# Expert softmaxes of all groups inside self-attention's turns, their weights kept in SBUF

## The diff under test

Self-attention's turns now carry, one to four groups behind, the whole of the experts' preparation: norm, logits (the transposed logits are matmuls of their own now, not transposes), both softmaxes and the transposes of their weights. xrT, combT and disp have a place for each of the 16 groups; the scratch of the softmaxes lies in buffers of cross-attention. The token norm is taken from one mean and variance in place of a layer norm followed by a sum of squares. On engines: ScalarE copies the transposed weights where VectorE did, GpSimd does the last multiplication of the dispatch softmax, and VectorE reads the logits from PSUM. The expert layer begins when the weights of all groups are there, and keeps hidden rows, Gelu, combine and projection; its ring has a sixth bank. VectorE's functions comb_max, disp_max, disp_differences, disp_sum and disp_rec hold the same operations as before. The diff is cut: removed lines of the expert turns, and moved functions, are left out.

```diff
-        xrT = sb("xrT", [P, 2, P])
-        c_nmax, c_sum, c_rec = sb("c_nmax", [P, 1]), sb("c_sum", [P, 1]), sb("c_rec_sb", [P, 2, 1])
-        comb = sb("comb", [P, SLOTS])
-        combT = sb("combT", [P, 2, NK, P])
+        xrT = sb("xrT", [P, G, P])
+        c_nmax, c_sum, c_rec = sb("c_nmax", [P, 1]), sb("c_sum", [P, G]), sb("c_rec_sb", [P, G])
+        combT = sb("combT", [P, G, SLOTS])
+        disp = sb("disp", [P, G, SLOTS])
...
+        QKB, DB, VB, XB, LB, OB, PB = bank[1], bank[2], bank[3], KVB, bank[5], bank[6], bank[7]
...
+            def turn_tokens(g):
+                pe.wait_ge(s["m_xr"], g + 1)
+                up_to(pe, "ln_xnT", TURNS[2 - 1] + G, TURNS[1] + g + 3)
+                at_least(pe, "m_xrT", g)
+                pe.transpose(XB[:, 0:P], xr[:], ident[:]).then_inc(s["m_xrT_mm"], 1)
...
+            def logits_T(g):
+                if isinstance(g, int) and g == 0:
+                    pe.wait_ge(s["f_wmean"], 2)
+                pe.wait_ge(s["m_xrT"], g + 1)
+                at_least(pe, "m_dT", g - 1)
+                at_least(pe, "m_dsub", g)
+                for k in range(NK):
+                    mm = pe.matmul(DB[:, k * P:(k + 1) * P], seT[:, k * P:(k + 1) * P], of_group(xrT, g), start=True, stop=True)
+                mm.then_inc(s["m_lgT_mm"], 1)
...
+            def body(g, par, near):
+                if near(1, 1):
+                    project(g + 1)
+                if near(-1):
+                    project_out(g - 1)
+                if near(-3):
+                    turn_comb(g - 3)
+                if near(-4):
+                    turn_disp(g - 4)
+                if near(-2):
+                    logits(g - 2)
+                if near(1, 1):
+                    project_v(g + 1)
+                if near(-2):
+                    logits_T(g - 2)
+                if near(0):
+                    turn_probs(g)
+                if near(-1):
+                    turn_tokens(g - 1)
+                if near(1):
+                    scores(g + 1)
+                if near(2, 2):
+                    turn_x(g + 2)
+                if near(0):
+                    values(g, par)
...
+            def body(g, par, near):
+                if near(0):
+                    probs_copy(g)
+                if near(-1):
+                    tokens_copy(g - 1)
+                if near(2, 2):
+                    norm_T(g + 2)
+                if near(0):
+                    values_copy(g)
+                if near(1):
+                    exps(g + 1)
+                if near(-2):
+                    comb_exp(g - 2)
+                if near(1, 1):
+                    value_blocks(g + 1, 1 - par)
+                if near(-2):
+                    comb_copy(g - 2)
+                if near(-2):
+                    disp_exp(g - 2)
+                if near(-3):
+                    disp_copy(g - 3)
+            pipeline(act, body, 2, 3)
...
+            def token_stats(g):
+                wait_apart(dve, (s["x_upd"], G + g + 1))
+                dve.bn_stats(m_st[:], row(g)).then_inc(s["m_st"], 1)
+                wait_apart(dve, (s["m_st"], g + 1), (s["m_xr"], g))
+                dve.bn_aggr(m_mv[:], m_st[:]).then_inc(s["m_mv"], 1)
+            def tokens(g):
+                dve.wait_ge(s["m_rn"], g + 1)
+                at_least(dve, "m_xrT_mm", g)
+                dve.tensor_scalar(xr[:], row(g), m_mv[:, 0:1], m_rn[:, 0:1], ALU.subtract, ALU.mult).then_inc(s["m_xr"], 1)
...
+            def body(g, par, near):
+                if near(0, 1):
+                    self_values(dve, g)
+                if near(-2):
+                    tokens(g - 2)
+                if near(1, 2):
+                    ln_apply(dve, 1, g + 1)
+                if near(-3):
+                    comb_max(g - 3)
+                if near(2, 2):
+                    ln_stats(dve, 1, g + 2)
+                if near(-3):
+                    disp_max(g - 3)
+                if near(0):
+                    maxes(g)
+                if near(0):
+                    differences(g)
+                if near(-3):
+                    disp_differences(g - 3)
+                if near(1, 1):
+                    self_rotary(dve, g + 1)
+                if near(0):
+                    sums(g)
+                if near(-1):
+                    update(g - 1)
+                if near(0):
+                    reciprocals(g)
+                if near(-1):
+                    token_stats(g - 1)
+                if near(0):
+                    normalise(g)
+                if near(-3):
+                    disp_sum(g - 3)
+                if near(-3):
+                    disp_rec(g - 3)
...
+            def token_scale(g):
+                wait_apart(pool, (s["m_mv"], g + 1))
+                pool.tensor_scalar(m_fl[:], m_mv[:, 1:2], LN_EPS, 1e-24 / D, ALU.add, ALU.mult).then_inc(s["m_fl"], 1)
+                wait_apart(pool, (s["m_fl"], g + 1))
+                pool.tensor_scalar(m_cl[:], m_mv[:, 1:2], m_fl[:, 0:1], None, ALU.max).then_inc(s["m_clip"], 1)
+                pool.wait_ge(s["m_clip"], g + 1)
+                pool.tensor_tensor(m_rn[:], m_cl[:], pow_half[:], ALU.pow).then_inc(s["m_rn"], 1)
+            def disp_out(g):
+                pool.wait_ge(s["m_drec"], g + 1)
+                at_least(pool, "m_dT_mm", g)
+                pool.tensor_tensor(d_p, d_e, d_rec[:].unsqueeze(2).broadcast_to([P, NK * BG, S]), ALU.mult).then_inc(s["m_d"], 1)
+            def body(g, par, near):
+                if near(0, 1):
+                    key_blocks(pool, g)
+                if near(-2):
+                    token_scale(g - 2)
+                if near(0, 1):
+                    query_blocks(pool, g)
+                if near(-1):
+                    add_bias(pool, 1, g - 1, r_s["bo"])
+                if near(-4):
+                    disp_out(g - 4)
+                if near(2, 2):
+                    ln_pow(pool, 1, g + 2)
+                if near(1, 1):
+                    self_rotate(pool, g + 1)
+            pipeline(pool, body, 2, 4)
...
-        RING = bank[0:4] + [bank[6]]
-        def out_bank(g):
-            return KVB if g < G - 1 else RING[4]
+        RING = bank[0:4] + [bank[6], KVB]
...
                 now, nxt, prev, last = near(0), near(1), near(-1), g == G - 1
                 if now:
                     hidden(g, 0)
+                if prev:
+                    combine(g - 1, 3)
+                if g == G:
+                    xattn_pe(pe, 1, "kv")
                 if nxt:
                     x_w1(g + 1)
                 if now:
                     hidden(g, 1)
                     combine(g, 0)
+                if prev:
+                    turn_ch(g - 1)
+                if g == G:
+                    xattn_pe(pe, 1, "kv1")
                 if now:
                     hidden(g, 2)
                     combine(g, 1)
+                if prev:
+                    project_out(g - 1)
+                if last:
+                    xattn_pe(pe, 1, "x")
+                if now:
+                    hidden(g, 3)
+                    combine(g, 2)
                 if last:
                     xattn_pe(pe, 1, "q")
...
             def body(g, near):
+                for k in range(NK):
+                    if near(0):
+                        gelu(g, k)
+                    if g == G - 1 and k == 2:
+                        xattn_act(act, 1, "x")
                 if g == 0:
                     xattn_act(act, 1, "bias")
                 if g == G - 1:
+                    xattn_act(act, 1, "q")
                     xattn_act(act, 1, "kv")
                 if g == G:
                     xattn_act(act, 1, "kv1")
...
             def body(g, near):
                 nxt, prev, last = near(1), near(-1), g == G - 1
                 if last:
                     ln_stats(dve, 3, 0)
                 if prev:
                     ch_copy(g - 1)
                 if last:
                     ln_apply(dve, 3, 0)
                 if nxt:
                     xw_copy(g + 1)
+                if g == -1:
+                    dve.wait_ge(s["m_c"], G)
+                    dve.reciprocal(c_rec[:], c_sum[:]).then_inc(s["m_crec"], 1)
+                if g == G:
+                    xattn_dve(dve, 1, "kv")
                 if prev:
                     chT_copy(g - 1)
+                    update(g - 1)
                 if g == G:
                     xattn_dve(dve, 1, "kv1")
```

More of the change, by code:

```diff
@@ L170, in apart @@
             def apart(g):
-                body(g, g % 2, lambda k: 0 <= g + k < G)
+                body(g, g % 2, lambda k, start=0: start <= g + k < G)
             if turn is not None:
@@ L180, in pipeline @@
             with eng.Fori(0, turns) as i:
-                body(2 * i + first, first % 2, lambda k: True)
-                body(2 * i + (first + 1), (first + 1) % 2, lambda k: True)
+                body(2 * i + first, first % 2, lambda k, start=0: True)
```

(153 more changed lines are left out.)

384 lines of the change are left out of this document (114 added, 270 removed).

## The program it belongs to

```python
x = x + _L0_xattn_ref(_layernorm(x), ctx_1024, ...)   # cross-attention
x = x + _L0_attn_ref(_layernorm(x), ...)              # self-attention, 16 heads, rotary
x = x + _L0_ffn_ref(_layernorm(x), ...)               # soft mixture of experts
x = x + _L1_xattn_ref(...); x = x + _L1_attn_ref(...); x = x + _L1_ffn_ref(...)

# _L0_ffn_ref
xn = rms_norm(x, gamma_x)
se = rms_norm(slot_embeds, gamma_slot)
logits = jnp.einsum('bsd,etd->bset', xn, se)          # 512 slots
dispatch = jax.nn.softmax(logits, axis=1)             # over the tokens of a batch
slots = jnp.einsum('bsd,bset->betd', xn, dispatch)
h = jax.nn.gelu(slots @ w1, approximate=False)
processed = h @ w2
combine = jax.nn.softmax(logits.reshape(b, s, e * t), axis=-1)
out = jnp.einsum('bnd,bsn->bsd', processed.reshape(b, e * t, d), combine)
```

## The kernel as it stood

| | |
|---|---|
| time, median of 3 runs | 1002.18 us (1000.67 to 1007.3) |
| the profiled execution's own time | 1002.88 us |
| its span | 1001.1 us |
| TensorE matmul (PE) busy | 876.3 us, 88% |
| VectorE (DVE) busy | 706.9 us, 71% |
| ScalarE (ACT) busy | 721.3 us, 72% |
| GpSimd (POOL) busy | 367.0 us, 37% |

### One profiled run, no edit

The page is one execution under the profiler, slowest core; times in us unless marked ns, Lnnn a source line. Parts: engine busy times, 40 slices in busy tenths (PEclk is TensorE's granted clock), DMA queues, the critical chain, the costliest instruction groups (busy, mean ns, idle before and its releaser), DMA issues. The chain is left out here.

```text
span 1001.1 us, 27644 instructions
## 1 busy us (share of the span) xinstructions
PE 876.3 (88%) x8072; PEld 576.6 (58%) x8074; DVE 706.9 (71%) x1999; ACT 721.3 (72%) x2021; POOL 367.0 (37%) x756
## 2 busy tenths in 40 slices
PE   6999999998688857899999999999999999793443
PEld 4777777776577732344444444777777777451121
DVE  3787787887688835655555543778777877687886
ACT  4888888887355514888998896888888888433555
POOL 3454464454677531001101002446545544431110
PEclk9999999999999967999999999999999999755555
DMA  6111111110000000000000000111111110000000
GB/s 211 39 37 31 42 31 37 37 37 28 1 1 0 1 1 1 1 2 1 1 2 1 1 2 11 36 39 31 37 37 37 37 31 23 2 0 1 1 21 21
DMA packets 23523, 22.71 MB, mean 23 GB/s; under 512 B 2224, under 2 KB 22960, under 8 KB 23344
## 3 DMA queue, kind: packets, MB, share of 16 engines
q1 hardware_dynamic: 23472, 22.06, 7.3%
HBM read 21.00 MB, written 1.05 MB: 22 GB/s over the span
## 5 line engine op out<-in xcount | busy, mean ns | idle before, releaser
L447 ACT ACTIVATE probs<-scores_ps,neg_max 128x257 f32<-128x257 f32 x512 | 236.0, 474 | 27.8 <-DVE neg_max L526 27.5
L526 DVE TENSOR_REDUCE neg_max<-scores_ps 128x1 f32<-128x257 f32 x512 | 184.1, 417 | 43.2 <-PE scores_ps L287 43.2
L295 PE MATMUL bank<-cols_first,probs 128*128 128x128 f32 x1024 | 147.4, 276 | 1.3 <-DVE x_all L560 1.3
L224 POOL TENSOR_SCALAR veps<-mv 128x1 f32<-128x1 f32 x96 | 21.3, 222 | 317.4 <-DVE mv L218 317.2
L1222 ACT ACTIVATE probs<-scores_ps 128x512 f32<-128x512 f32 x205 | 111.4, 616 | 22.8 <-PE scores_ps L1115 18.3
L295 PEld LDWEIGHTS bank<-cols_first,probs 128*128 128x128 f32 x1024 | 115.5, 141 | 19.4 <-issue 16.3
L287 PE MATMUL scores_ps<-kT,q_bd 32*128 32x257 f32 x1024 | 110.7, 429 | 2.0 <-ACT probs L447 0.2
L447 ACT ACTIVATION_READ_ACCUMULATOR probs<-scores_ps,neg_max 128x1 f32 x512 | 104.2, 204 | 0.0
L669 POOL TENSOR_TENSOR oH<-oT 128x256 f32<-128x256 f32 x32 | 23.3, 727 | 191.1 <-DVE oT L553 191.1
L545 DVE COPY v_key<-bank 128x256 f32<-128x256 f32 x128 | 54.3, 424 | 46.9 <-PE bank L274 29.5
L1115 PE MATMUL scores_ps<-xw,disp 32*128 32x512 f32 x410 | 85.2, 655 | 0.0
(11 more groups left out here) (209 smaller groups left out, 1973.0 us busy)
## 6 DMA issues: line engine op xcount, KB each, us to landing
ctxT<-in_ctx_main SPq DMA_DIRECT2D x128, 128.0 KB, 2.0
cols_last<-in_cols_last SPq DMA_DIRECT2D x1, 1057.5 KB, 10.0
x_all<-in_x SPq DMA_DIRECT2D x1, 960.0 KB, 7.2
cols_moe<-in_cols_moe SPq DMA_DIRECT2D x1, 769.0 KB, 7.7
cols_self<-in_cols_self SPq DMA_DIRECT2D x1, 646.0 KB, 8.2
out_x<-x_all SPq DMA_DIRECT2D x1, 512.0 KB, 3.0
out_x<-x_all SPq DMA_DIRECT2D x1, 384.0 KB, 2.6
cols_first<-in_cols_first SPq DMA_DIRECT2D x1, 371.5 KB, 2.9
```

What stands on the lines that cost most here:

```text
L295: mm = pe.transpose(PTB[k][:, (c % 2 * KB + kb) * P:(c % 2 * KB + kb + 1) * P], probs[:, b, c, kb * P:(kb + 1) * P], ident[:])
L447: nc.scalar.activation(probs[:, b, c, :], bank[c][:, 0:KM + 1], ACT.Exp, bias=neg_max[:, b, c:c + 1], scale=1.0, accum_out=row_sum[:, b, c ...
L526: dve.tensor_reduce(neg_max[:, b, c:c + 1], bank[c][:, 0:KM + 1], AX.X, ALU.max, negate=True).then_inc(s["mx_sb"], 1)
```

## A guess before measuring

The prediction took VectorE to bound self-attention and TensorE the expert stage. Its terms, -43 (experts), -14 (gap), +46 (self-attention) and +3 (slower start), summed to about -8 us, giving 994 us, 80% range 978 to 1012 us.

## Measured

About level: a run takes 0.36% more time than it did.

The changed kernel takes 1006.1 us (median of 20 runs, 1003.42 to 1009.86) against 1003.08 us for the kernel before (20 runs, 1000.02 to 1007.3): a ratio of 1.0036, 95% interval 1.0025 to 1.0047. It is slower by 0.36%, and the prediction of 994 us was on the wrong side. Single executions of the changed kernel lie up to 6 us apart (1003.42 us at a mean granted clock of 0.918, 1009.86 us at 0.906), so one profile is compared with another stretch by stretch.

What follows compares the result with a forecast made beforehand.

Steps and rivals of the forecast that it cites:

- +3 for its start: Start of self-attention: a slower start was to cost 3 us more.
- TensorE's expert turn falls to 10.9 us: Expert stage: logits and transposes leave TensorE's turn of 13.75 us, which falls to about 10.9; fifteen steps save 43 us.
- The gap shrinks to some 30 us, saving 14: Between self-attention and experts: 43.6 us shrink to some 30, only last softmax chain and first group's filling left; saves 14.
- About 9.8 us a group in self-attention: Self-attention: VectorE gets 3.7 us more on about 6.1 us a group; fifteen steps take 147 us against 100.9, costing 46.
- On a loop that VectorE already bounds: Self-attention before the change: VectorE, busy 21.27 of 25 us, was taken to bound the loop near 6.1 us a group.
- The strongest other way: Self-attention: longer chain through TensorE, ScalarE, GpSimd does not hide, turn 11.2 us, kernel 1015 us; no chance of its own.

## Afterwards

### Why the prediction was wrong

The prediction was -8 us: -43 in the expert stage, -14 in the gap between the stages, +46 in self-attention, +3 for its start. Measured in the profiled executions: -39.8, -7.8, +43.4, +2.9, and +2.6 that it did not have. That is +1.3 us; the medians differ by 3.0 us. So the forecast was 9.3 us too low: 6.2 us in the gap, 3.2 us in the expert stage and 2.6 us at the end, while self-attention came out 2.6 us cheaper than forecast. The measured 1006.1 us lies inside the range of 978 to 1012 us.

**The main cause of the outcome**: the work that left a stage bound by TensorE went into a stage where VectorE had little time free, and there it cost what it had saved (43.4 us against 47.6 us in the expert stage and the gap). What turned this from a gain into a small loss is shown: some of the moved operations made VectorE and GpSimd stand still for each other. A scaling of 128 columns that takes 0.33 us alone took 1.07 us, ending just after a GpSimd operation beside it. With the query blocks taken off GpSimd and made by ScalarE, the standing still only moved to the neighbour and self-attention stayed at 144.0 us (ratio to the kernel before 1.0000); with the same work and GpSimd held back during VectorE's two short operations it took 134.8 us and the kernel 995.19 us, ratio 0.9926. So it was the order of GpSimd's operations, not their amount, that made the difference of 9.2 us in self-attention, more than the 3.0 us by which the change missed the kernel before.

**"TensorE's expert turn falls to 10.9 us"**: right in mechanism. TensorE stayed the bound (25.00 busy us of 25) and the turn came to 166.5 / 15 = 11.1 us; the term was mis-sized by 3.2 us. A full turn fell by 3.14 us, from 14.41 us (updates at 461.41 and 475.82 us) to 11.27 us (at 479.00 and 490.27 us), even more than the 2.85 us that the forecast took off. But the forecast took that off all fifteen steps of a mean of 13.75 us, and the last two steps of the kernel before (12.36 and 6.60 us) were short already, with no preparation of a next group left to take away; they came to 10.21 and 9.54 us.

**"The gap shrinks to some 30 us, saving 14"**: this step failed, and it is the largest part of the miss. The gap came to 35.8 us and saved 7.8. The forecast named the last group's softmax chain and the first group's filling, gave no sum for them, and put TensorE's clock at nothing; but TensorE idled for 2.5 us in the last groups' softmaxes and then ran its first sets at half speed (2.09 us for a set that takes 1.14 us). With unused transposes to keep it busy the gap was 33.0 us, so the clock is 2.8 us of the 5.8 us by which it is longer than 30. What makes up the other 3 us was not tested.

**"About 9.8 us a group in self-attention"**: right for a wrong reason, and so by luck. The turn was 9.79 us in the middle of the stage, 9.62 us in the mean. The forecast added 3.7 us of operations to a turn of 6.1 us, in which VectorE was busy for 21.27 of 25 us: 8.9 us of operations at their old lengths and 0.9 us of idle time. In the trace VectorE had hardly any idle time (19.07 of 20 us busy), and about 1.3 us of a turn was standing still; the one stood in for the other. With two of the three collisions gone a turn took 9.07 us.

**"On a loop that VectorE already bounds"**: only half right. In the kernel before, a turn took 5.96 us, and in each VectorE stood idle for 0.7 us until ScalarE's exponentials were there (total, times, longest between 290 and 340 us):

```profile
DVE s_sum_sb L906 <- ACT s_e L860: 6.3, 9, 0.7
```

The moved work filled that time. In the changed kernel, leaving out one VectorE operation of 0.68 us shortened the turn by 0.36 us, and by 0.26 us with the two operations kept apart; then VectorE waits for TensorE's projection. VectorE is the bound by a few tenths of a microsecond.

**The end**: the stretch after the last expert update is 2.6 us longer. The forecast had no term for it. About 1 us of it goes with the clock: between 628 and 633 us the changed kernel's granted clock was 0.66, and the three variants of it that kept 1.00 there (the query blocks on ScalarE; that with two operations kept apart; and that without the row maximum) took 378.1 to 378.5 us in place of 379.4. The other 1.5 us are open.

**The strongest other way**, that the longer chain does not hide and a turn takes 11.2 us, did not come true as told: the chain hid, at 9.79 us. The real rival was a collision, and it was not among those named. A forecast of -8 us that is the difference of two sums near 50 us could not carry a chance of 0.41 for over 1% faster.

### What to carry to other kernels

Moving work from a stage that one engine bounds to a stage that another bounds pays only the slack of the second one: read the receiving engine's busy share in that stretch first (here 21.27 of 25 us before, so 0.9 us a turn were free for 3.7 us of work), and count the turns that really shed the work, since the last ones of a pipeline may not have held it. When VectorE and GpSimd are both busy, look for VectorE operations between SBUF tensors that take longer than in another place of the same trace and end just after a GpSimd operation; put GpSimd's large operations beside VectorE's reads of PSUM. Fix that by order and not by load, and look at what the wait does to the chain behind it: giving the key blocks an earlier place shortened the third operation from 1.12 to 0.85 us and made the turn longer, 9.22 us for 9.07. And where a stage ends and TensorE idles, look at its granted clock before the length of the next stretch is put down to an edit.

### What the runs showed of the hardware

- A VectorE operation that stands still counts as busy in the profile: 19.07 of 20 us were shown while about 13% of a turn was waiting.
- The exclusion also holds a tiny GpSimd operation: 128x1 took 0.63 us behind a 128x512 VectorE multiplication and 0.19 us without it.
- The reductions and subtractions that read PSUM, and the statistics of one SBUF input (0.29 us beside GpSimd's key blocks), kept their lengths beside GpSimd.
- 29 transposes that nothing reads made the gap 2.8 us shorter, since TensorE's sets behind them ran in 1.14 us and not in 2.09 us. In the changed kernel and its six variants the gap's length follows the granted clock: 33.0 us at 1.00, 36.9 us at 0.74.
